# Moving the loop's turn by one stage in an eight-image kernel: the next image's scan convolution ends the program of an image

### Which function is being tuned?

```python
x = x + _L0_conv_ref(_gn(x), ...)             # group norm, then:
xz = _conv1x1(input_f, in_w, in_b)
x, z = jnp.split(xz, 2, axis=1)               # z: the gates, used only at the end
f1 = _conv1x1(x, c1_w, c1_b)                  # in_w and c1_w are one product here
f2 = _conv2s2(f1, c2_w, c2_b)
f3 = _conv2s2(f2, c3_w, c3_b)
# _ssm, run for two directions on f3, f2 and f1 (16 states each):
xd = jnp.einsum('bdl,kd->blk', x, xw)
delta = jax.nn.softplus(jnp.einsum('blr,dr->bld', dts, dtw) + dtb)
dA = jnp.exp(delta[..., None] * A)
dBx = delta[..., None] * Bs[:, :, None, :] * xt[..., None]
h = h * da + dbx                              # the scan; then y = sum(h * c)
...
out = out1 * jax.nn.silu(z)
return _conv1x1(out, out_w, out_b)
# then attention and the feed-forward layer on the tokens of the image
```

### What does the change do?

The four groups of `F1` of an image are computed at the end of the turn before (for image 0 in the prologue), after fc2, and ACT keeps them there. The last turn computes them too, from a copy of image 0 that nobody uses. A turn now begins with the projections. Gate groups 0 to 2 follow the first step's product, in banks 4 to 6; gate group 3 goes to bank 3, half in unit 0 and half in unit 1 of the scans, and ACT keeps it in unit 2. delta*u of the first group of scans gets a buffer of its own, `DU_FIRST`, so that `XN` may be read longer, and the wait of DVE for the last gate group is dropped.

```diff
@@ -254,6 +254,7 @@
         SPQ = region(1024, [2, L1])
         SPP = region(3072, [L1])
         DU = region(4096, [DCOLS])
+        DU_FIRST = region(37344, [L1])
         DELTA = region(4096 + DCOLS, [DCOLS])
         LSQS = region(11520, [DT, QUARTER])
         LR = region(38624, [QUARTER])
@@ -312,6 +313,8 @@
         setup_dve = sem("setup_dve")
 
 
+        first_pe = sem("first_pe")
+        first_act = sem("first_act")
         gn_first = {name: Signal(sem(f"gn_first_{name}"), n) for name, n in GN_RAISES.items()}
 
         x_in = signal("x_in", 32)
@@ -432,6 +435,17 @@
             pe.matmul(ps[:, bank + k, 0:2], gmat[:], src[:, 0:2], start=True, stop=False)
             pe.matmul(ps[:, bank + k, 0:2], gmat[:], src[:, 2:4], start=False, stop=True).then_inc(s["pe"].sem, 1)
 
+        def scans_conv(pe, n):
+
+            j, o = divmod(n, DT)
+            for ct in range(CT):
+                mm = pe.matmul(ps[:, n, :], wf[:, ct, P * o:P * o + P], XN[:, ct, BANK * j:BANK * j + BANK], start=ct == 0, stop=ct == CT - 1)
+            return mm
+
+        def keep_scans(n):
+            j, o = divmod(n, DT)
+            return nc.scalar.activation(F1[:, o, BANK * j:BANK * j + BANK], ps[:, n, :], ACT.Identity, bias=f1_b[:, o:o + 1])
+
         def group_std(act, s, bank):
 
             act.wait_ge(*s["pe"](2))
@@ -509,6 +523,11 @@
                 pe.wait_ge(consts_set, CONSTS)
                 for k in range(2):
                     group_means(pe, gn_first, k, 5)
+                pe.wait_ge(setup_dve, SETUP_DVE)
+                pe.wait_ge(setup_act, SETUP_ACT)
+                pe.wait_ge(*gn_first["dve"](20))
+                for n in range(4):
+                    scans_conv(pe, n).then_inc(first_pe, 1)
 
             @block.scalar
             def _(act):
@@ -524,6 +543,11 @@
                 a, n = VEC["Al1"][0], 96
                 nc.scalar.activation(vecs[:, a:a + n], vecs[:, a:a + n], ACT.Exp).then_inc(setup_act, 1)
                 group_std(act, gn_first, 5)
+                act.wait_ge(setup_dve, SETUP_DVE)
+                for n in range(4):
+                    act.wait_ge(first_pe, n + 1)
+                    keep_scans(n).then_inc(first_act, 1)
+                act.wait_ge(first_act, 4)
 
             @block.vector
             def _(dve):
@@ -612,14 +636,12 @@
                 @block.tensor
                 def _(pe):
 
-                    def conv_in(w, n):
-                        j, o = divmod(n % 4, DT)
-                        for ct in range(CT):
-                            mm = pe.matmul(ps[:, n, :], w[:, ct, P * o:P * o + P], XN[:, ct, BANK * j:BANK * j + BANK], start=ct == 0, stop=ct == CT - 1)
-                        mm.then_inc(conv_pe.sem, 1)
-
-                    for n in range(4):
-                        conv_in(wf, n)
+                    def gate_conv(n, bank, cts=range(CT)):
+                        j, o = divmod(n, DT)
+                        for ct in cts:
+                            mm = pe.matmul(ps[:, bank, :], wz[:, ct, P * o:P * o + P], XN[:, ct, BANK * j:BANK * j + BANK], start=ct == 0, stop=ct == CT - 1)
+                        if ct == CT - 1:
+                            mm.then_inc(conv_pe.sem, 1)
 
                     def conv_2x2(k, o, ci, q):
 
@@ -630,7 +652,8 @@
                                 pe.wait_ge(*c23_in(32))
                                 pe.wait_ge(*step_act(2))
                             else:
-                                pe.wait_ge(*conv_act(6))
+                                pe.wait_ge(*conv_act(2))
+                                pe.wait_ge(*z_act(4))
                         v = src[:, ci, :].rearrange("p (h a w c) -> p h a w c", h=side // 2, a=2, c=2)
                         mm = pe.matmul(ps[:, bank, n * o:n * o + n], w[:, ci, q, P * o:P * o + P], v[:, :, q // 2, :, q % 2],
                                        start=ci == 0 and q == 0, stop=ci == DT - 1 and q == 3)
@@ -659,7 +682,8 @@
                             pe.wait_ge(*low_done[part](1))
                             pe.wait_ge(*low_act(2 * part + 1))
                         if t < 4:
-                            pe.wait_ge(*z_act(t + 1))
+                            if t < 3:
+                                pe.wait_ge(*z_act(t + 1))
                         else:
                             pe.wait_ge(*scanned(t - 3))
                         if g.level == 1:
@@ -722,18 +746,15 @@
                             mm = pe.matmul(ps[:, VAR_BANK, 0:width], ones_d[:], LSQS[:, h, 0:width], start=h == 0, stop=h == DT - 1)
                         mm.then_inc(var_pe.sem, 1)
 
-                    conv_in(wz, 4)
                     for j in range(2):
-                        pe.wait_ge(*conv_act(2 * j + 2))
                         mm = project(1, j, 0, BANK, F1[:, :, BANK * j:BANK * j + BANK])
                         mm.then_inc(xp_pe.sem, 1)
-                    conv_in(wz, 5)
                     for j in range(2):
                         pe.wait_ge(*dts_act(j + 1))
                         mm = spread_dt(1, 0, 2 + j, 0, BANK, BANK * j)
                     mm.then_inc(dt_pe.sem, 1)
-                    conv_in(wz, 6)
-                    conv_in(wz, 7)
+                    for n in range(3):
+                        gate_conv(n, RING_BANK + n)
                     pe.wait_ge(*hi_act(1))
                     pe.wait_ge(*xc_act(1))
                     pe.wait_ge(*rest_dve(1))
@@ -745,10 +766,13 @@
                             ahead += 1
                         if u >= 2:
                             sum_states(u - 2)
+                        if u < 2:
+                            pe.wait_ge(*step_act(2))
+                            gate_conv(3, 3, range(2 * u, 2 * u + 2))
                         for piece in CONV_AFTER.get(u, ()):
                             conv_2x2(*piece)
                         if u == 13:
-                            pe.wait_ge(*conv_act(8))
+                            pe.wait_ge(*conv_act(4))
                             for j in range(2):
                                 mm = project(2, 2 + j, 0, BANK, F1[:, :, BANK * j:BANK * j + BANK])
                             mm.then_inc(xp_pe.sem, 1)
@@ -969,21 +993,18 @@
                                 group_means(pe, gn_next, ht // 4, 0)
                             mm = pe.matmul(ps[:, 6 + o, :], W2[:, ht, P * o:P * o + P], HM[:, ht, :], start=ht == 0, stop=ht == HT - 1)
                         mm.then_inc(fc2_pe.sem, 1)
+                    pe.wait_ge(*gn_next["dve"](20))
+                    for n in range(4):
+                        scans_conv(pe, n).then_inc(conv_pe.sem, 1)
 
                 @block.scalar
                 def _(act):
 
                     nc.scalar.preload_act_table_set(EXP_AND_LN)
-                    def keep_in(dst, bias, n, done):
-                        j, o = divmod(n % 4, DT)
+                    def keep_z(n, bank):
+                        j, o = divmod(n, DT)
                         act.wait_ge(*conv_pe(n + 1))
-                        nc.scalar.activation(dst[:, o, BANK * j:BANK * j + BANK], ps[:, n, :], ACT.Identity, bias=bias(o)).then_inc(done.sem, 1)
-
-                    def keep_z(n):
-                        keep_in(Z, lambda o: vec("in_bz", o), n, z_act)
-
-                    for n in range(4):
-                        keep_in(F1, lambda o: f1_b[:, o:o + 1], n, conv_act)
+                        nc.scalar.activation(Z[:, o, BANK * j:BANK * j + BANK], ps[:, bank, :], ACT.Identity, bias=vec("in_bz", o)).then_inc(z_act.sem, 1)
 
                     def gates():
                         act.wait_ge(*z_act(4))
@@ -994,7 +1015,7 @@
 
                     def keep_conv(k, o):
                         dst, n, name, bank = ((F2, L2, "c2_b", 2), (F3, L3, "c3_b", 3))[k]
-                        act.wait_ge(*conv_pe(8 + 2 * k + 2))
+                        act.wait_ge(*conv_pe(4 + 2 * k + 2))
                         nc.scalar.activation(dst[:, o, :], ps[:, bank, n * o:n * o + n], ACT.Identity, bias=vec(name, o)).then_inc(conv_act.sem, 1)
 
                     def keep_dt(rows, cs):
@@ -1110,25 +1131,24 @@
                         act.wait_ge(*rstd_act(2 * m + 1))
                         nc.scalar.activation(r, r, ACT.Exp, bias=0.5 * math.log(scale), scale=-0.5).then_inc(rstd_act.sem, 1)
 
-                    keep_z(4)
                     for j in range(2):
                         act.wait_ge(*xp_pe(j + 1))
                         keep_dt(ps[:, j, :], slice(BANK * j, BANK * j + BANK))
                     keep_rows(0)
-                    keep_z(5)
                     steps(0)
                     exponential(0)
                     for q in range(3):
                         first_quad(q, SPQ[:, q, :] if q < 2 else H[:, 0, :])
                     keep_low(0)
-                    keep_z(6)
-                    keep_z(7)
+                    for n in range(3):
+                        keep_z(n, RING_BANK + n)
                     decays(0)
```

(11 more changed lines are left out.)

### What does the profiler show before the change?

One profiled execution on the slowest core, in us unless ns is written; L12 is line 12 of the kernel. 1 busy time (PEld: TensorE's weight loads), 2 busy tenths in 40 slices (PEclk: granted clock), 3 DMA queues, 4 the chain that ended last, 5 costly groups with the idle time before them and its releaser, 6 DMA issues. The chain is left out here.

```text
span 6379.0 us, 51312 instructions
## 1 busy us (share of the span) xinstructions
PE 5589.8 (88%) x17632; PEld 2508.9 (39%) x17632; DVE 4374.9 (69%) x5690; ACT 2516.8 (39%) x3268; POOL 3076.5 (48%) x1460
## 2 busy tenths in 40 slices
PE   6879988799888998789987899878998789987899
PEld 3343443434434344343433434334343344433434
DVE  3985649866497665966559675596656967479574
ACT  2533335333353333534335333453334534244332
POOL 1863518534285442844438353383534825258352
PEclk9999999999999999999999999999999999999999
DMA  3420024100241002410024100240003400034001
GB/s 130 145 77 0 1 87 145 70 1 21 77 144 60 0 27 82 144 50 0 27 90 145 40 1 27 100 148 27 1 27 110 152 14 1 27 123 142 10 1 40
DMA packets 101754, 401.01 MB, mean 63 GB/s; under 512 B 11464, under 2 KB 12512, under 8 KB 96864
## 3 DMA queue, kind: packets, MB, share of 16 engines
q1 hardware_dynamic: 101440, 397.20, 17.5%
HBM read 379.16 MB, written 17.99 MB: 62 GB/s over the span
## 5 line engine op out<-in xcount | busy, mean ns | idle before, releaser
L1608 POOL TENSOR_TENSOR arena<-arena 128x1024 f32<-128x1024 f32 x512 | 1206.0, 2360 | 1538.6 <-DVE arena L1337 1379.0
L1636 POOL TENSOR_TENSOR arena<-arena 128x1024 f32<-128x1024 f32 x448 | 1079.7, 2410 | 1483.4 <-ACT arena L1264 1430.6
L1337 DVE TENSOR_TENSOR_SCAN arena<-arena,ps 128x512 f32<-128x512 f32 x1024 | 1268.6, 1239 | 0.2
L692 PE MATMUL ps<-arena,ident 128*128 128x512 f32 x2048 | 988.5, 602 | 18.3 <-POOL arena L1608 18.3
L1077 ACT ACTIVATE arena<-arena,vecs 128x1024 f32<-128x1024 f32 x512 | 587.3, 1147 | 639.6 <-DVE arena L1337 636.5
L1264 ACT ACTIVATE arena<-ps 128x1024 f32<-128x1024 f32 x512 | 519.7, 1025 | 665.7 <-PE ps L877 647.7
L1480 DVE TENSOR_REDUCE maxima<-ps 128x1 f32<-128x1024 f32 x512 | 607.6, 1221 | 241.9 <-PE ps L854 237.3
L1317 DVE TENSOR_TENSOR ps<-arena,ps 128x512 f32<-128x512 f32 x1024 | 689.4, 674 | 33.3 <-PE ps L667 29.3
L667 PE MATMUL ps<-scans,sel 96*128 96x512 bf16 x1024 | 377.6, 399 | 364.9 <-DVE arena L1337 338.8
L875 PE MATMUL ps<-qk_parts 128*128 128x512 f32 x2048 | 621.1, 425 | 24.8 <-DVE arena L1493 14.8
L887 PE MATMUL ps<-arena 128*64 128x512 f32 x2048 | 522.3, 611 | 0.0
(11 more groups left out here) (162 smaller groups left out, 7363.1 us busy)
## 6 DMA issues: line engine op xcount, KB each, us to landing
arena<-c_rows SPq DMA_DIRECT2D x552, 512.0 KB, 3.6
arena<-in_x SPq DMA_DIRECT2D x34, 1024.0 KB, 8.8
arena<-in_fc SPq DMA_DIRECT2D x8, 2048.0 KB, 13.4
out<-arena SPq DMA_DIRECT2D x32, 512.0 KB, 2.8
arena<-in_proj SPq DMA_DIRECT2D x9, 1024.0 KB, 4.8
scans<-in_c SPq DMA_DIRECT2D x8, 1024.0 KB, 5.5
arena<-in_c SPq DMA_DIRECT2D x8, 1024.0 KB, 8.6
arena<-in_fc SPq DMA_DIRECT2D x1, 4096.0 KB
```

The lines of the kernel that those rows point to most:

```text
L692: mm = pe.matmul(out, ident[:], HC[:, u % 3, BANK * k:BANK * k + BANK], start=False, stop=n == N_STATE - 1)
L1337: ins = nc.vector.tensor_tensor_scan(h[:, cs][:, w], DECAY[:, u % 2, cs][:, w], ring(t)[:, w], start, ALU.mult, ALU.add)
L1608: ins = nc.gpsimd.tensor_tensor(HC[:, u % 3, :], H[:, u % 3, :], CB[:, j % 3, :], ALU.mult)
L1636: nc.gpsimd.tensor_tensor(sums, PR[:, 0, :] if kt == 1 else sums, PR[:, i % 4, :], ALU.add).then_inc(den_pool.sem, 1)
```

### What were the times without the change?

| | us |
|---|---|
| median of 3 runs | 6375.31 (6374.62 to 6388.23) |
| the profiled execution | 6380.64, its span 6379.0 |
| PE busy | 5589.8 (88%) |
| DVE busy | 4374.9 (69%) |
| POOL busy | 3076.5 (48%) |
| ACT busy | 2516.8 (39%) |

### What happened to the run time?

Change in run time: -1.4%.

The changed kernel takes 6289.49 us (median of 4 runs, 6286.81 to 6297.77) against 6380.99 us for the kernel before, timed beside it (6374.62 to 6388.23). The ratio is 0.9857, 95% interval 0.9841 to 0.9872: faster by 91.5 us, 1.4%. The profiled execution took 6288.86 us, its span 6287.2.

A forecast was written before the change was run, and what follows sets the result against it. Nothing overlaps at the head of a turn, and nearly saturated DVE sets the pace from the first scan. Gains of 77 and 4 less 7 give 74 us, 6301; the forecast was 6303 us, range 6285 to 6335.

The forecast's parts named there:

- DVE sets the pace from the first scan on: Scans behind the head of a turn: DVE is busy 7.78 of 7.80 us, so an earlier first scan brings everything forward.
- The turn comes later: End of fc2 to PE's start: PE waits for the moved convolution, starting near 889.9 us instead of 882.27, 7.6 later.
- The head shrinks from 42 to 22 us after PE's start: Head of a turn: the first scan comes some 22 us after PE's start instead of 42, near 912.2 us.
- Net per turn 12 us, less 1 for a colder clock: Each turn: net gain 12 us, 1 taken off because PE has holes; 11 us, seven times, 77 us.
- Image 0 gains about 4 us, the last turn pays about 7: Both ends of the loop: image 0 gains about 4 us, convolution not hidden; the last turn loses about 7 on unused groups.
- Gate group 3 is free among the scans: First scans: its 3.4 us of PE cost nothing, as DVE sets the pace and PE was busy 5.14 of 7.80 us.
- The strongest way to the other side: Head of a turn: PE stays at the lower clock, 20 us become 34, a turn loses about 2; about 6395 us.

### Why the prediction held, and where its sum was short

The main cause: 88 of the 92 us between the spans come from the seven turns of the loop, where the time from the end of fc2, the last product of an image, to the next image's first scan fell from 54.42 to 41.84 us. Two mechanisms share it: the scans' convolution runs while the last additions and stores of the image are made, and two gate groups no longer stand ahead of the first step product (the one with `dtw`, from which the step delta is made). With only the gate groups moved, a turn took 47.29 us and the kernel 6331.57 us; with only the convolution moved, a turn took 48.49 us and the kernel 6342.95 us, against 6375.66 us for the kernel before beside them.

The forecast was 6303 us (6285 to 6335); 6289.49 us was measured, in the range, near its fast end. The forecast gain was 74 us by its sum, counted from 6375 us; the measured one is 91.5.

- **DVE sets the pace from the first scan on, so an earlier first scan brings everything forward.** Held. The level 1 scans, those over `F1` and the first of an image, take 231.57 us per image before and 231.46 after, with DVE busy 6.90 of 6.90 us in the first two units.
- **The turn comes later, because it now waits for the convolution: PE's start 7.6 us later.** Held: 19.3 us after fc2's end instead of 11.4, 7.9 us later. The stores had been estimated to land 6.9 us after fc2; with PE made to wait for them, it waited 6.72 us. That is what the convolution is hidden behind: with this overlap taken away the kernel took 6370.25 us, nearly the time before and 39 us more than with the convolution left at the head of the turn (6331.57). Here moving it pays only through the overlap.
- **The head shrinks from 42 to 22 us after PE's start.** Held: 22.5 us. PE's chain and DVE's were said to be about as long; the row of B, which the first scan needs, starts 0.05 us after DVE's preparation and 0.17 us after PE's second step product.
- **Net per turn 12 us, less 1 for a colder clock.** This is the term that was mis-sized: 11 us were put down and 12.58 us measured, which makes 11 of the missing 17 us in seven turns. Some 7 of the 11 come from the choice of the turn. The one that was read, at 870.8 us, was the shortest of the seven: 53.39 us against a mean of 54.42. In the five longest PE started 11.6 to 12.0 us after fc2's end instead of 11.5, and the cold convolution took 16.6 to 17.1 us, not 15.69. In the turn that was read the gain was 11.53 us. The terms by themselves gave 12.4 there (20 less 7.6), rounded down to 12; so most of the 1 us taken off for clock was spent, but in one place: the projection took 6.2 us, where 3.4 and a slow start of 1.8 had been put. Behind it the granted clock was 1.00 up to the scans.
- **Image 0 gains about 4 us, the last turn pays about 7.** Held in size: 5.1 us, counted from the end of its group norm, and 7.9 us. The convolution of image 0 is moved in front of the loop and not hidden; moving it alone cost that image 1.4 us, so its gain is the gates'.
- **Gate group 3 is free among the scans.** Held: the level 1 scans did not grow. More was at stake than its 3.43 us: with it ahead of the scans and delta*u back over the normalized image, DVE waited 4.04 us for it, the turn grew by 4.1 us, and the kernel took 6327.44 us. Most of the 4.1 us is the group itself, as PE's second step product came 3.44 us later.
- **What the sum did not have.** The bodies of the images (first scan to fc2's end) were shorter by 0.67 us each, 5.4 us in all, and the first group norm ended 1.1 us earlier. This is luck, as far as these traces tell. Image 0 alone gives 4.2 of the 5.4 us. One stage, the feed-forward stage, takes either 99.35 or 101.03 us with the same work, and four of eight images had the long form before, three after: 1.7 us. With only the gate groups moved the mean body was 732.12 us, longer than the 731.80 before, and with only the convolution moved 731.33, so the bodies do not follow the change.
- **The strongest way to the other side, PE at the lower level through the whole head,** did not come: the granted clock was 0.58 for the 6.2 us of the projection and 1.00 for the 14.45 us behind it, and the three gate groups took 10.57 us at each of the seven turns.

### What carries over to other kernels?

At the turn of a hardware loop look for the last work that no other engine has to wait for, and for the first work of the next turn whose inputs are ready before the turn: put the second behind the first. Charge it what it delays: here the turn came 7.9 us later and 15.7 us or more left the head. Then sort the head by what the first long chain needs; work that is read only at the end of the image (here the gates) goes where another engine sets the pace, and a buffer that it still reads has to stay alive, or the first chain waits for it (4.04 us here, with the last gate group ahead of the scans and its input about to be overwritten). Read all the turns of a trace and not one: the shortest and the longest of seven differed by 1.7 us, and an error of 1 us in one counts seven times.

### What did the runs show of the hardware that was not expected?

At the turn of the loop the engines do not start together. In the changed kernel the last work ahead of the second turn, a copy of ACT, ends at 874.82 us. SP issues at 876.56 us, PE starts at 879.73 and ACT at 879.79, with "issue" as the only reason named. At the entry into the first turn all three start within about 0.1 us. The timeline of the changed kernel:

```profile
109.33 1.28 ACT L1003 ACT_TABLE_LOAD   x1 [0.49 <-PEq L483]
109.40 0.35 SPq L596 DMA_DIRECT2D scans<-in_c  x1
109.44 3.65 PE L665 MATMUL ps<-arena,xw 128*104 128x512 f32 x8 [1.32 <-PEq L483]
...
879.79 1.28 ACT L1003 ACT_TABLE_LOAD   x1 [4.97 <-issue]
```

So a taken turn costs PE and ACT some 3 us more than SP, in the kernel before too (879.11 for SP, 882.27 for PE). Over the seven turns of both kernels PE starts 3.2 to 3.7 us after SP. The Trainium skill says in "Runtime: NRT & Kernel Launch", section "Instruction fetch mechanics", that a taken branch to a target outside the fetched pages has to fetch it before it goes on. The late starts of PE and ACT agree with that, but no run here separates the fetch from the barrier, so this cause stays argued and not shown.

The feed-forward stage, from the last division of the attention to fc2's end, has two lengths, 99.35 and 101.03 us. Windows of the kernel before, one image in the long form (from:to and length in us; busy us and instructions of PE, PEld, DVE, ACT and POOL; granted clock, DMA share, GB/s): PE waited 2.43 us ahead of 816.42 us, and the clock was 0.76 behind it.

```profile
800.00:816.00 16.00, 12.29 (x36) 6.39 (x35) 10.86 (x20) 6.16 (x9) 0.00 (x0) 1.00 0.70 257
816.00:823.00 7.00, 6.58 (x20) 4.94 (x21) 6.93 (x10) 2.75 (x4) 0.00 (x0) 0.76 0.00 0
```

The wait alone does not decide it. It stands at the same instruction in all sixteen images of the two kernels, 2.42 to 2.43 us long, and the granted clock fell behind it in seven of them. In the first image of the changed kernel it stayed at 1.00. With only the gate groups moved six of eight images had the long form, and with PE waiting for the stores none. What else decides is open.
